# Two output tiles' low-rank matmuls on the two row halves of the array, in a cross-attention and ternary-FFN block

**Profile.** One profiled execution on the slowest core, in us unless ns is written; L12 is line 12 of the kernel. 1 busy time (PEld: TensorE's weight loads), 2 busy tenths in 40 slices (PEclk: granted clock), 3 DMA queues, 4 the chain that ended last, 5 costly groups with the idle time before them and its releaser, 6 DMA issues.

```text
span 187.0 us, 3324 instructions
## 1 busy us (share of the span) xinstructions
PE 177.7 (95%) x1196; PEld 158.2 (85%) x1196; DVE 152.6 (82%) x314; ACT 105.8 (57%) x237; POOL 91.8 (49%) x97
## 2 busy tenths in 40 slices
PE   6899999879999999999999999999999999999893
PEld 5878887769987887989978879999888899988792
DVE  0179999988898899997499999874889897649974
ACT  4388996788247888450247885602478940228900
POOL 8552599994110955533326466333264843415500
PEclk9999999999999999999999999999999999999999
DMA  5989300000000000000020000000200000020003
GB/s 155 326 301 412 143 4 0 0 0 4 0 0 4 0 0 0 5 2 0 14 102 0 2 0 4 0 0 4 112 0 2 4 0 0 4 109 4 0 0 112
DMA packets 4040, 8.53 MB, mean 46 GB/s; under 512 B 782, under 2 KB 2105, under 8 KB 3897
## 3 DMA queue, kind: packets, MB, share of 16 engines
q1 hardware_dynamic: 4025, 8.33, 12.6%
HBM read 6.23 MB, written 2.10 MB: 45 GB/s over the span
## 4 chain that ended last, share of the span: by engine, by line
PE 64%; DVE 23%; ACT 5%; issue 4%; DMA 2%; SPq 0%; DVEq 0%; ACTq 0%
PE ps_o L1131 5%; PE ps_o L1132 4%; PE ps_t L1047 4%; PE ps_h L1106 3%; PE ps_h L1105 3%; PE ps_t L1034 3%; PE ps_s L1089 3%; DVE tern L777 3%; PE ps_s L1090 3%; PE ps_s L1091 3%; PE ps_s L1065 3%; PE ps_s L1063 3%; DVE r_lo L735 3%; PE ps_s L1064 3%; PE ps_o L1089 2%
## 5 line engine op out<-in xcount | busy, mean ns | idle before, releaser
L337 POOL TENSOR_TENSOR square<-relu 128x512 f32<-128x512 f32 x21 | 25.4, 1212 | 9.4 <-ACT relu L444 9.2
L330 POOL TENSOR_TENSOR probs<-probs,inv_sum 128x616 f32<-128x616 f32 x12 | 14.6, 1216 | 21.8 <-DVE inv_sum L716 21.6
L1105 PE MATMUL ps_h<-x2nT_hi,w1T 128*128 128x512 f32 x56 | 22.7, 406 | 0.0
L1106 PE MATMUL ps_h<-x2nT_lo,w1T 128*128 128x512 f32 x56 | 22.1, 395 | 0.0
L735 DVE TENSOR_TENSOR r_lo<-square,r_hi 128x512 fp32r<-128x512 f32 x24 | 20.7, 874 | 0.5 <-POOL square L337 0.5
L444 ACT ACTIVATE relu<-ps_h,scale 128x512 f32<-128x512 f32 x24 | 16.4, 682 | 8.3 <-PE ps_h L1109 8.2
L342 POOL TENSOR_TENSOR x_sb<-y_scaled,x_sb 128x256 f32<-128x256 f32 x12 | 8.8, 734 | 22.8 <-DVE y_scaled L742 22.8
L1063 PE MATMUL ps_s<-a_hi,xnT_hi 128*128 128x308 f32 x56 | 19.9, 356 | 0.0
L416 ACT ACTIVATE x2nT_hi<-ps_t 128x512 fp32r<-128x512 f32 x8 | 4.3, 595 | 26.4 <-PE ps_t L1034 26.4
L1131 PE MATMUL ps_o<-w2T,r_hi 128*128 128x256 f32 x72 | 18.4, 291 | 0.3 <-DVE r_lo L735 0.3
L1132 PE MATMUL ps_o<-w2T,r_lo 128*128 128x256 f32 x72 | 17.8, 281 | 0.0
(11 more groups left out here) (224 smaller groups left out, 571.0 us busy)
## 6 DMA issues: line engine op xcount, KB each, us to landing
x_sb<-in_x_dram SPq DMA_DIRECT2D x4, 512.0 KB, 10.0
out_dram<-x_sb SPq DMA_DIRECT2D x3, 512.0 KB, 2.6
wfc_sb<-in_L_ffn_w_fc_dram SPq DMA_DIRECT2D x1, 1024.0 KB, 9.3
wproj_sb<-in_L_ffn_w_proj_dram SPq DMA_DIRECT2D x1, 1024.0 KB, 9.0
wq_sb<-in_L_xattn_W_q_dram SPq DMA_DIRECT2D x1, 512.0 KB, 5.0
wo_sb<-in_L_xattn_W_o_dram SPq DMA_DIRECT2D x1, 512.0 KB, 9.7
out_dram<-x_sb SPq DMA_DIRECT2D x4, 128.0 KB, 1.9
wk_sb<-in_L_xattn_W_k_dram SPq DMA_DIRECT2D x1, 384.0 KB, 4.1
```

The source lines that it names most:

```text
L337: pool.tensor_tensor(square[:, m % RING], relu[:, m % RING], relu[:, m % RING], ALU.mult).then_inc(square_done, 1)
L1105: pe.matmul(ps, w1T[:, k, m], x2nT_hi[:, k], start=(k == 0), stop=False)
L1106: pe.matmul(ps, w1T[:, k, m], x2nT_lo[:, k], start=False, stop=False)
```

**Timings so far.**

| what | before |
|---|---|
| time, median of 3 (lowest, highest) | 189.48 us (188.85, 189.64) |
| span of the profiled execution, first to last instruction | 187.0 us |
| TensorE busy, matmuls (weight loads) | 177.7 us, 95% (158.2 us, 85%) |
| VectorE busy | 152.6 us, 82% |
| ScalarE busy | 105.8 us, 57% |
| GpSimd busy | 91.8 us, 49% |
| chain that ended last: TensorE, VectorE, ScalarE | 64%, 23%, 5% |
| granted TensorE clock, mean | 0.999 |

**Reference program.**

```python
x = x + tanh(g_xattn) * cross_attention(layernorm(x), ctx)        # 8 heads of 64, 77 context rows
n = layernorm(x)
h = bitlinear(n, w_fc) + gate * (n @ v.T @ fast_b.T @ u.T)         # 1024 hidden, rank 16
r = maximum(h, 0.0)
x = x + tanh(g_ffn) * bitlinear(r * r, w_proj)
```

**Patch.** The low-rank term is laid out in 64 rows (four groups of 16) and stands twice, in rows 0 to 63 for even output tiles and in rows 64 to 127 for odd ones. The two low-rank matmuls of a pair of output tiles stand next to each other, each on its own half of the rows, and both tiles of a pair are finished there. The transposed u takes four 128-column blocks in place of eight. The low parts are now made by one operation over all 128 rows with a mask of rows, into a tile of their own. Output tile 6 goes to another PSUM bank, and the waits for free banks follow.

```diff
-    GROUPS = 4
+    TERMS = 4
+    GROUPS = 8
     GP = P // GROUPS
+    PAIR = TERMS * RANK
...
+        HIDDEN = (ps_h[:, 0], ps_h[:, 1], ps_h[:, 0], ps_h[:, 1], ps_h[:, 0], ps_h[:, 1], ps_o[:, 1], ps_h[:, 0])
...
-                act.activation(relu[:, m % RING], ps_h[:, m % 2], ACT.Relu, scale=scale1[:, m, 0:1]).then_inc(relu_done, 1)
+                act.activation(relu[:, m % RING], HIDDEN[m], ACT.Relu, scale=scale1[:, m, 0:1]).then_inc(relu_done, 1)
...
             def z_lo(f, to=ps_h[:, 1]):
                 dve.wait_ge(z_hi_done, f + 1)
-                rows = slice(2 * GP, 3 * GP)
-                dve.tensor_tensor(z[rows], to[rows], z[rows].bitcast(F32), ALU.subtract).then_inc(z_ready, 1)
+                dve.scalar_tensor_tensor(out=z[:], in0=z_hi[:].bitcast(F32), scalar=z_low_rows[:, 0:1], in1=to[:],
+                                         op0=ALU.mult, op1=ALU.add).then_inc(z_ready, 1)
...
+            for rows, group in ((z_low_rows, 1), (u_low_rows, 2)):
+                columns = ident[:].rearrange("p (r g n) -> p r g n", r=2, g=TERMS)[:, :, group]
+                last = dve.tensor_reduce(rows[:], columns, AX.XY, ALU.add, negate=True)
+            last.then_inc(low_rows_ready, 1)
...
-            def hidden_low(m, to=None):
-                pe.matmul(ps_h[:, m % 2] if to is None else to, uT[:, m], z[:], start=False, stop=True).then_inc(h_filled, 1)
+            def hidden_low(pair, to=HIDDEN):
+                for half in range(2):
+                    rows = slice(PAIR * half, PAIR * half + PAIR)
+                    pe.matmul(to[2 * pair + half], uT[rows, pair], z[rows], start=False, stop=True).then_inc(h_filled, 1)
...
-            def transpose_u(n):
-                for q in range(4):
-                    last = pe.transpose(banks[4 + n][:, P * q:P * q + P], u_groups[:, 4 * n + q], ident[:])
-                last.then_inc(uT_filled, 1)
-
...
-            transpose_u(0)
+            for q in range(KH // 2):
+                last = pe.transpose(banks[4][:, P * q:P * q + P],
+                                    u_terms[:, 2 * q:2 * q + 2].rearrange("p t g r -> p (t g r)"), ident[:])
+            last.then_inc(uT_filled, 1)
             transpose_probs(0, 2)
             transpose_probs(0, 3)
-            transpose_u(1)
             transpose_probs(0, 4)
...
                     hidden_main(f, 0)
                     scores(i, 1)
                     pe.wait_ge(z_ready, f + 1)
+                    hidden_main(f, 1)
                     hidden_low(0)
-                    hidden(f, 1)
                     transpose_probs(i, 0)
                 scores(i, 2)
...
                 hidden(f, 2)
                 hidden(f, 3)
+                hidden_low(1)
                 scores(i, 3)
                 transpose_probs(i, 1)
                 hidden(f, 4)
                 hidden(f, 5)
-                hidden(f, 6)
+                hidden_low(2)
+                hidden(f, 6, head)
                 transpose_probs(i, 2)
                 hidden(f, 7)
+                hidden_low(3)
                 transpose_probs(i, 3)
...
             for m in range(2, KH):
                 if m >= 6:
                     wait_last_relu(pe, m - 6)
                 hidden_main(f, m, LAST_H[m])
-                hidden_low(m, LAST_H[m])
+                if m % 2:
+                    hidden_low(m // 2, LAST_H)
```

More of the change, by code:

```diff
@@ L95, in block_kernel @@
             tern1 = early("tern1", [P, KH, D], BF16)
-            u_groups = early("u_groups", [P, KH, P])
+            u_terms = early("u_terms", [P, KH, TERMS, RANK])
             below2 = early("below2", [P, KD, HID], BF16)
@@ L135, in block_kernel @@
         bvT = sb("bvT", [P, KD, P], F32R)
-        uT = sb("uT", [P, KH, P], F32R)
+        uT_hi = sb("uT_hi", [P, KH // 2, P], F32R)
+        uT = sb("uT", [P, KH // 2, P], F32R)
+        z_hi = sb("z_hi", [P, TOK], F32R)
         z = sb("z", [P, TOK], F32R)
+        z_low_rows = sb("z_low_rows", [P, 1])
+        u_low_rows = sb("u_low_rows", [P, 1])
         w1T = sb("w1T", [P, KD, KH, P], F32R)
@@ L188, in block_kernel @@
         z_filled, z_hi_done, z_ready = map(sem, ("z_filled", "z_hi_done", "z_ready"))
+        low_rows_ready = sem("low_rows_ready")
         col_ready = sem("col_ready")
@@ L315, in _ @@
             pool.memset(ones[:], 1.0).then_inc(consts_ready, 1)
-            pool.memset(u_groups[:], 0.0).then_inc(consts_ready, 1)
             def rstd1_step(i):
@@ L451, in normalise_xn, with split_z_hi @@
                 last.then_inc(xn_ready, 1)
-            def z_hi(f, to=ps_h[:, 1]):
+            def split_z_hi(f, to=ps_h[:, 1]):
                 act.wait_ge(z_filled, f + 1)
-                act.activation(z[:], to[:], ACT.Identity).then_inc(z_hi_done, 1)
+                act.activation(z_hi[:], to[:], ACT.Identity).then_inc(z_hi_done, 1)
             def square_full(f, m, head=False):
@@ L541, in w1_step, with uT_step @@
                                ACT.Identity).then_inc(w1T_ready, 1)
[L543 to L546, removed]
+            def uT_step():
+                act.wait_ge(uT_filled, 1)
+                act.activation(uT_hi[:], banks[4].rearrange("p (t n) -> p t n", t=4), ACT.Identity).then_inc(uT_hi_done, 1)
             w1_step(0)
@@ L550, in _ @@
             split_probs(0, 3)
-            uT_step(0)
+            uT_step()
             split_probs(0, 4)
             w1_step(1)
-            uT_step(1)
             normalise_xn(1)
@@ L569, in both @@
                     w2_step(1)
-                    z_hi(f, FIRST_Z)
+                    split_z_hi(f, FIRST_Z)
                     exp_step(i, 1)
                 else:
-                    z_hi(f)
+                    split_z_hi(f)
                     exp_step(i, 0)
@@ L613, in _ @@
             both(NS - 1, last=True)
-            z_hi(NS - 1, LAST_Z)
+            split_z_hi(NS - 1, LAST_Z)
             for m in range(KH):
@@ L808, in _ @@
             dve.wait_ge(gates_in, 48)
-            dve.wait_ge(consts_ready, 10)
-            for g in range(GROUPS):
-                last = dve.scalar_tensor_tensor(out=u_groups[:, :, GP * g:GP * g + RANK], in0=u_sb[:], scalar=gates[:, 2:3],
+            for g in range(TERMS):
+                last = dve.scalar_tensor_tensor(out=u_terms[:, :, g], in0=u_sb[:], scalar=gates[:, 2:3],
                                                 in1=inv_scale1[:].unsqueeze(2).to_broadcast([P, KH, RANK]),
@@ L845, in _ @@
             dve.wait_ge(bvT_hi_done, 1)
-            cols = slice(3 * GP, 4 * GP)
-            dve.tensor_tensor(bvT[:, :, cols], banks[1][:, 0:KD * P].rearrange("p (k n) -> p k n", k=KD)[:, :, cols],
-                              bvT[:, :, cols].bitcast(F32), ALU.subtract).then_inc(bvT_ready, 1)
+            low = bvT[:].rearrange("p k (r g n) -> p (k r) g n", r=2, g=TERMS)[:, :, TERMS - 1]
+            dve.tensor_tensor(low, banks[1][:, 0:KD * P].rearrange("p (k r g n) -> p (k r) g n", k=KD, r=2, g=TERMS)[:, :, TERMS - 1],
+                              low.bitcast(F32), ALU.subtract).then_inc(bvT_ready, 1)
             split_probs(0, 2)
@@ L856, in _, with uT_split @@
                                      op0=ALU.is_gt, op1=ALU.subtract).then_inc(tern2_dve_half_done, 1)
[L858 to L862, removed]
+            def uT_split():
+                dve.wait_ge(uT_hi_done, 1)
+                dve.wait_ge(low_rows_ready, 1)
+                dve.scalar_tensor_tensor(out=uT[:].rearrange("p t n -> p (t n)"), in0=uT_hi[:].rearrange("p t n -> p (t n)").bitcast(F32),
+                                         scalar=u_low_rows[:, 0:1], in1=banks[4],
+                                         op0=ALU.mult, op1=ALU.add).then_inc(uT_ready, 1)
             residual_add(0, 0, FIRST_OUT)
-            uT_split(0)
+            uT_split()
             ln2_stats_step(0, 0)
@@ L885, in both @@
                 if head:
-                    uT_split(1)
                     split_x2n(f, 0)
@@ L1074, in attend @@
                     pe.wait_ge(shifted, TT * i)
-                elif t == 2 and head:
-                    pe.wait_ge(w2T_ready, 2)
                 elif t == 2:
-                    pe.wait_ge(y_scaled_done, TT * (i - 1))
+                    pe.wait_ge(relu_done, KH * (i - 1) + 7)
                 elif t == 3:
@@ L1094, in low_rank @@
             def low_rank(f, to=ps_h[:, 1]):
[L1095 to L1099, removed]
+                for k in range(KD):
+                    pe.matmul(to, bvT[:, k], x2nT_hi[:, k], start=(k == 0), stop=False)
+                    last = pe.matmul(to, bvT[:, k], x2nT_lo[:, k], start=False, stop=(k == KD - 1))
                 last.then_inc(z_filled, 1)
             def hidden_main(f, m, to=None):
-                ps = ps_h[:, m % 2] if to is None else to
+                ps = HIDDEN[m] if to is None else to
                 for k in range(KD):
@@ L1106, in hidden_main, with hidden @@
                     pe.matmul(ps, w1T[:, k, m], x2nT_lo[:, k], start=False, stop=False)
```

(24 more changed lines are left out.)

**Outcome.** Slower: a run takes 2.3% more time than it did.

The changed kernel takes 193.58 us (median of 4, 193.19 to 193.77) against 189.34 us before (median of 4, 188.85 to 189.64). The ratio is 1.0227, 95% interval 1.0206 to 1.0248: slower by 4.2 us, outside the range of the prediction.

What follows compares the result with a forecast made beforehand. TensorE was taken as fullest, with VectorE's normalisation also setting the end in the second stage and 0.68 us to spare in the third. Stage terms -0.25, +0.75, +0.15 and -0.1 gave +0.55 us: 190.0 us, range 188.2 to 191.4.

Steps and rivals of the forecast that it cites:

- Each pair saves about 0.23 us of TensorE: On TensorE, a pair's two half-row low-rank matmuls run side by side: about 0.23 us saved per pair, 3.7 us over 16 pairs.
- The change of array hides behind VectorE: Upward risk: changing between full and half array costs TensorE time at each pair, but most pairs hide behind VectorE; no size.
- First stage -0.25 us, since both tiles were always finished together: First stage: both tiles were always finished together, so only the saving ahead of the third scores counts, -0.25 us.
- Second stage +0.75, third +0.15 us, by way of the first square: Later first relu delays GpSimd's square and VectorE's subtraction: second stage +0.75 us; third +0.8 against 0.68 to spare, about +0.15.
- VectorE to be busy without a gap behind the first square: Second and third stages: VectorE is busy from the moved subtraction to the last normalisation, so that end moves too.
- Last chunk -0.1 us: Last chunk: set by relu, square and subtraction rather than by TensorE, so only -0.1 us.
- Nothing ahead of the first stage: Ahead of the first stage: four fewer transposes of u, one copy and one subtraction are off the chain, counted as nothing.

**Why the prediction was wrong.**

The kernel became 4.2 us slower, 193.58 against 189.34 us; 190.0 us and no measurable change was forecast. The main cause is that output tiles are finished in pairs: with this alone put into the kernel before (with the bank and the waits that it needs), operands and arithmetic unchanged, it took 191.74 against 189.50 us, 2.2 us more. The second cause is the change of TensorE between full and half rows: with the pairs of the changed kernel on all 128 rows it took 192.19 us, 1.4 us less than 193.58. The 0.45 us between 191.74 and 192.19 us are not resolved. The figures by stage below come from one profiled execution of each kernel; for the pairing alone they add up to 3.0 us, where the medians give 2.2 us.

- **Each pair saves about 0.23 us of TensorE: wrong in sign.** The two matmuls do run side by side. But where main matmuls stand on both sides, the stretch from the last one ahead of a pair to the second one behind it takes 1.09 us with half rows, and 0.93 us with two full-row matmuls one after the other. The weights of the pair, and of the main matmul behind it, are loaded only at its start and no longer ahead. With one half-row matmul at a time the stretch is 1.08 us as well, and that kernel took 197.44 us. The Trainium skill, page "TensorEngine Tiling (Array Packing)", section "Key Properties", says that changing the tiling mode drains TensorE, while tiles of one mode work in parallel. By that rule each pair pays for going over and coming back; both traces with half rows agree, with 0.32 us ahead of the pair and 0.34 us behind the first main matmul after it, where full-row steps take 0.23 us.
- **The change of array hides behind VectorE: right for the first stage alone.** It was named as a risk without a price. Half rows cost 0.06 us in the first stage, but 0.43, 0.33 and 0.49 us in the second, the third and the last chunk.
- **First stage -0.25 us, since both tiles were always finished together: wrong.** That is so for tiles 0 and 1 only; tiles 2, 4 and 6 are late there too. Pairing alone made this stage 0.89 us longer. VectorE's subtractions for tiles 1 and 2 took 1.20 and 1.38 us on the chain in place of 0.85 and 0.81 us, since GpSimd's later squares ran at the same time. With fills (GpSimd writing zeros) in place of the squares, pairing still made the stage 0.61 us longer, through the exponential behind the relu of tile 4.
- **Second stage +0.75, third +0.15 us, by way of the first square: the direction was right, the path wrong and the size too small.** Pairing alone cost 0.94 and 0.83 us. The wait for the first square came (0.90 us in the second stage of the changed kernel), but finishing tile 0 early took it away and gave back only 0.2 us in each of the two stages and nothing in the median, 191.70 against 191.74 us. VectorE then waited for the exponentials of the third and fourth token tiles, which ScalarE has behind the relus of tiles 2 and 4, and these relus wait for their pairs. With the two exponentials moved ahead of the relus as well, the two stages took 37.77 and 34.05 us, against 37.65 and 34.08 us before, and the kernel 190.62 us. The prediction also took VectorE to be busy without a gap behind the first square, for the same time as before. But in the second stage its subtractions for tiles 1 and 2, which had taken 1.37 and 1.47 us with squares at the same time, now took 0.68 us each, and it waited instead. I had followed one late tile through one engine and had not asked what else stands behind a late relu on ScalarE.
- **Last chunk -0.1 us: wrong.** It took 0.76 us more, 0.32 of it by pairing alone.
- **Nothing ahead of the first stage: wrong by 0.2 us at least.** The profiled execution came there 0.86 us later. Two small reductions that make the row masks stand on VectorE ahead of the first scores and account for 0.19 us: from the cast in front of them to the subtraction behind them are 0.46 us where there were 0.27 us. The rest comes from eight matmuls of the key projection that took 2.21 us in place of 1.22 us. They took 2.03 to 2.21 us in the three profiles with the new prologue, and 1.22 to 1.64 us in five of the six with the old one, but 2.26 us in the sixth, so whether the change does this is open. The four transposes and the copy saved gave nothing.

What stays open: no kernel took both ways away from the first stage at once, so that pairing would be free there without them is argued, not shown. The exponentials were moved only together with tile 0, so their share alone is not known. What the last chunk loses by pairing (0.32 us) was not taken apart. The medians give no number for the changed folding of the weights (192.19 against 191.74 us, ranges that overlap).

**What to carry to other kernels.**

Two half-row matmuls side by side between full-row ones cost TensorE more here (1.09 us with the steps around them) than the same two on the full array (0.93 us). The second half-row matmul was free and the change of the array was not, so half rows would need more such matmuls standing together for each change; that was not tried. When a result is released later, go through the queue of the engine that takes it: every step behind it in that queue can be late too, and here, in the second and third stages, an unrelated exponential carried most of the loss, not the square that was waited for. Where two waits lie close behind each other, take away both before one is cleared of blame.

**What the runs showed of the hardware.**

How long VectorE takes to subtract two 128x512 tiles in SBUF depends on what GpSimd does in that time. With the squares the same instruction took 0.67 us at best, and 1.47 us here in the kernel with the pairing alone (timelines of GpSimd and VectorE):

```profile
70.30 2.49 POOL L338 TENSOR_TENSOR square<-relu 128x512 f32<-128x512 f32 x2 [0.93 <-ACT relu L445]
70.42 1.47 DVE L736 TENSOR_TENSOR r_lo<-square,r_hi 128x512 fp32r<-128x512 f32 x1
```

It goes the other way round, too. In the kernel before, a square that began at 114.07, while VectorE was at such subtractions, took 1.88 us where a square takes 1.04 us at best, and the two subtractions that ran meanwhile, from 113.77 on, kept their 0.68 us each:

```profile
114.07 1.88 POOL L337 TENSOR_TENSOR square<-relu 128x512 f32<-128x512 f32 x1 [0.54 <-ACT relu L444]
```

With fills for the squares (same kernel before, timelines of GpSimd and VectorE) the subtraction is at its shortest though the fill runs within it:

```profile
72.63 0.53 POOL L337 MEMSET square<- 128x512 f32 x1 [1.57 <-ACT relu L443]
72.64 0.68 DVE L734 TENSOR_TENSOR r_lo<-square,r_hi 128x512 fp32r<-128x512 f32 x1
```

The kernel before took 186.98 us in that way, 2.5 us less than with its squares. By the profiled executions this comes from the first stage (1.25 us) and the second (0.71 us); the third stayed at 34.08 us, though there, too, the subtraction for tile 1, of 1.37 us at 140.68, was down to 0.68 us. Some of the gain may come from squares that are ready sooner. The Trainium skill, page "SBUF — State Buffer", section "Who interferes with whom", says that a VectorE instruction with two SBUF inputs contends with a GpSimd instruction that reads SBUF, and not with one that only writes it. The traces agree: beside fills, which write only, the subtraction takes 0.68 us.
